# Loads of x and swapped copies of constants moved out of the opening block of a one-core MoE and attention kernel

**Trace summary.** How to read it: one execution, slowest core, us unless ns; L and a number is a source line. 1 busy time by engine, 2 the same in 40 slices (tenths; PEclk the granted TensorE clock), 3 DMA queues, 4 the chain that set the end, 5 groups by cost and what they waited for, 6 DMA issues and landing times. The chain is left out here.

```text
span 1885.6 us, 33081 instructions
## 1 busy us (share of the span) xinstructions
PE 1615.4 (86%) x11568; PEld 1085.3 (58%) x11568; DVE 1065.0 (56%) x1584; ACT 959.3 (51%) x1539; POOL 1054.0 (56%) x797
## 2 busy tenths in 40 slices
PE   4656997389999999999999999999999976919992
PEld 4445775256566556556556656656656646717771
DVE  5543665665665665665655565555565564616663
ACT  4544775354544544544544544544544544717771
POOL 2572666055665665665655665666566531754663
PEclk9987999579999999999999999999999985959996
DMA  8484772540010010010001001001001001225755
GB/s 233 112 253 156 226 230 95 144 153 30 29 49 26 29 44 33 29 46 29 29 28 49 26 29 49 26 31 48 27 29 48 26 31 50 92 92 178 228 198 142
DMA packets 107949, 160.30 MB, mean 85 GB/s; under 512 B 20452, under 2 KB 83305, under 8 KB 100096
## 3 DMA queue, kind: packets, MB, share of 16 engines
q1 hardware_dynamic: 97792, 141.08, 23.3%
q0 software_dynamic: 9984, 16.96, 2.7%
HBM read 82.59 MB, written 44.38 MB: 67 GB/s over the span
## 5 line engine op out<-in xcount | busy, mean ns | idle before, releaser
L1061 POOL TENSOR_TENSOR pacc<-pacc,Pr 128x768 f32<-128x768 f32 (+3 forms) x320 | 549.0, 1716 | 213.4 <-ACT Pr L1293 198.2
L1293 ACT ACTIVATE Pr<-sc 128x1024 f32<-128x1024 f32 (+1 forms) x322 | 243.6, 767 | 236.8 <-PE sc L1510 236.8
L1523 PE MATMUL zp<-Pr,Vs 128*64 128x512 f32 (+3 forms) x1536 | 290.1, 499 | 0.0
L1088 DVE TENSOR_REDUCE halves<-sc 128x2 f32<-128x1024 f32 (+1 forms) x192 | 209.0, 1088 | 141.7 <-PE sc L1482 87.2
L442 POOL DMA_INDIRECT expert_rows<-yall,ring x184 | 185.2, 1007 | 174.9 <-DVE yall L600 131.6
L571 DVE TENSOR_TENSOR act_l<-act_f,act_h 128x512 fp32r<-128x512 f32 x248 | 171.6, 692 | 156.2 <-ACT act_f L693 156.2
L43 POOL TENSOR_TENSOR pacc<-Pr,ones_g 128x1024 f32<-128x1024 f32 x64 | 121.3, 1895 | 203.5 <-ACT Pr L1293 203.5
L436 POOL DMA_INDIRECT sorted_rows<-rows,slot_i x128 | 133.4, 1042 | 125.1 <-DVE expert_i L559 86.8
L1523 PEld LDWEIGHTS zp<-Pr,Vs 128*64 128x64 f32 x1536 | 93.2, 136 | 145.5 <-issue 120.6
L692 ACT ACTIVATE act_h<-bank,wslot 128x512 fp32r<-128x512 f32 x184 | 127.0, 690 | 61.5 <-PE bank L786 61.4
L1495 PE MATMUL sc<-QH,KH 64*128 64x512 f32 (+3 forms) x644 | 125.6, 386 | 14.2 <-issue 7.0
(11 more groups left out here) (221 smaller groups left out, 3681.8 us busy)
## 6 DMA issues: line engine op xcount, KB each, us to landing
wslot<-split_weights SPq DMA_DIRECT2D x47, 1026.5 KB, 5.5
xbh<-xh_g SPq DMA_DIRECT2D x33, 512.0 KB, 3.0
xbl<-xl_g SPq DMA_DIRECT2D x33, 512.0 KB, 3.7
ring<-sorted_rows SPq DMA_DIRECT2D x46, 260.0 KB, 5.6
split_weights<-wslot SPq DMA_DIRECT2D x9, 1024.0 KB, 7.5
sorted_rows<-ring SPq DMA_DIRECT2D x4, 1495.0 KB, 12.4
sorted_rows<-empty SPq DMA_DIRECT2D x1, 5980.0 KB, 19.4
yall<-in_L_ffn_W SPq DMA_DIRECT2D x16, 256.0 KB, 6.7
```

The costliest lines, as they stand in the source:

```text
L1061: nc.gpsimd.tensor_tensor(old, old, new, ALU.add).then_inc(padd_ready, 1)
L1088: nc.vector.tensor_reduce(out, bank[:, :, 0:w], AX_X, ALU.max, negate=True).then_inc(wide_free, 1)
L1293: nc.scalar.activation(Pr[s % NPR][:, :, 0:w], banks_of(f"S{s}")[:, :, 0:w], ACT.Exp, scale=SCALE).then_inc(p_ready, 1)
L1523: last = mm(zp[h, q0 - CH * k:CH], Vs[turn // 2 % 2][:, kt, turn % 2 * P + a * C:turn % 2 * P + (a + 1) * C], Pr[s % NPR][:, a, 0:w], star ...
```

**Old kernel.**

| | before |
|---|---|
| time, median of three runs | 1885.53 us |
| time of the profiled execution | 1887.61 us |
| span of its profile | 1885.6 us |
| TensorE busy | 1615.4 us (86%) |
| VectorE busy | 1065.0 us (56%) |
| GpSimd busy | 1054.0 us (56%) |
| ScalarE busy | 959.3 us (51%) |
| mean granted TensorE clock | 0.934 |

**Reference program.**

```python
def ffn(h):                                   # 8 experts, top 2, F = 512, and a shared expert
    probs = softmax(h @ Wg)
    vals, idx = top_k(probs, 2)
    w = vals / (sum(vals) + 1e-9)
    out = sum over the 2 chosen e of  w_e * (silu(h @ W1[e] + b1[e]) @ W2[e] + b2[e])
    return out + 0.1 * (silu(h @ Ws1 + bs1) @ Ws2 + bs2)

x = x + 0.5 * ffn(layernorm(x))
x = x + causal_attention(layernorm(x))        # 16 heads of 64, then W_out and b_out
x = x + 0.5 * ffn(layernorm(x))
```

**Change tried.** The opening block's SyncE queue asks for the first quarter of x and for the gate only. The other three quarters are asked for at the head of the queue of the first feed-forward block, ahead of the raw expert weights. The four swapped copies are issued at the head of the attention's queue, ahead of its weights; the wait for the mask goes. On VectorE the statistics of the first two quarters stand in front of the split of the gate's weights.

```diff
--- before.py
+++ after.py
@@ -74,26 +74,24 @@
         return self.stack.enter_context(self.nc.semaphore(f"{name}_{self.n}"))
 
 
+def load_x(g, sp, x, q):
+
+    TC = g.resid.shape[1] // 4
+    at = slice(q * TC, (q + 1) * TC)
+    sp.dma_start(g.resid[:, at, :], x.rearrange("b (t p) d -> p (b t) d", p=P)[:, at, :]).then_inc(g.rows_loaded[q], 16)
+
+
 def load_constants(nc, g, x, wg):
 
     with ExitStack() as st:
         c = Ctx(nc, st)
-        zeroed, made, masked = (c.sem(x) for x in ("c_zeroed", "c_made", "c_mask"))
+        zeroed, made = (c.sem(x) for x in ("c_zeroed", "c_made"))
         block = st.enter_context(nc.Block())
-        T = g.resid.shape[1]
 
         @block.sync
         def _(sp):
-            TC = T // 4
+            load_x(g, sp, x, 0)
             sp.dma_start(g.wg_raw[:], wg).then_inc(g.wg_loaded, 16)
-            for q in range(4):
-                at = slice(q * TC, (q + 1) * TC)
-                sp.dma_start(g.resid[:, at, :], x.rearrange("b (t p) d -> p (b t) d", p=P)[:, at, :]).then_inc(g.rows_loaded[q], 16)
-            sp.wait_ge(masked, 1)
-            for to, source in ((g.ident_s, g.ident_b), (g.mask_s, g.mask)):
-                for a in range(2):
-                    sp.dma_start(to[a * (P // 2):(a + 1) * (P // 2), :],
-                                 source[(1 - a) * (P // 2):(2 - a) * (P // 2), :]).then_inc(g.swapped, 16)
 
         @block.vector
         def _(dve):
@@ -114,7 +112,7 @@
             nc.gpsimd.affine_select(out=g.ident_b[:], in_=g.ident_b[:], **diag)
 
             nc.gpsimd.affine_select(out=g.mask[:], in_=g.mask[:], compare_op=ALU.is_ge, fill=NEG,
-                                    base=0, pattern=[[-1, P]], channel_multiplier=1).then_inc(masked, 1)
+                                    base=0, pattern=[[-1, P]], channel_multiplier=1)
             E = g.rank.shape[1]
 
             nc.gpsimd.iota(g.rank_i[:], pattern=[[-1, E]], base=E, channel_multiplier=0).then_inc(made, 1)
@@ -322,6 +320,8 @@
         @block.sync
         def _(sp):
             if first:
+                for q in range(1, 4):
+                    load_x(g, sp, g.x, q)
                 for k in range(2):
                     weights.load(sp, order[k], raw[k], raw_loaded[k])
             weights.load_shared_biases(nc, sp, shared_bias, shared_bias_loaded)
@@ -474,12 +474,12 @@
                 nc.vector.tensor_tensor(g.xl[:, at], bank[q % 4][:], f32(g.xh[:, at]), ALU.subtract).then_inc(lo_ready, 1)
 
             nc.vector.memset(chosen[:, T, :], 0.0)
+            moments_of(0)
+            moments_of(1)
             dve.wait_ge(g.wg_loaded, 16)
             nc.vector.tensor_copy(wgs[:, 0, :], g.wg_raw[:]).then_inc(wg_split, 1)
             dve.wait_ge(wg_split, 1)
             nc.vector.tensor_tensor(wgs[:, 1, :], g.wg_raw[:], f32(wgs[:, 0, :]), ALU.subtract).then_inc(wg_split, 1)
-            moments_of(0)
-            moments_of(1)
             scales_of(0)
             moments_of(2)
             scales_of(1)
@@ -983,6 +983,9 @@
                     sp.dma_start(back_rows[q - 2][k], routes.results[r0:r0 + S, :].rearrange("(t p) d -> p t d", p=P)
                                  ).then_inc(g.rows_loaded[q], 16)
 
+            for to, source in ((g.ident_s, g.ident_b), (g.mask_s, g.mask)):
+                for a in range(2):
+                    sp.dma_start(to[a * C:(a + 1) * C, :], source[(1 - a) * C:(2 - a) * C, :]).then_inc(g.swapped, 16)
             weights(0)
             sp.dma_start(raw_v, wv.rearrange("d h c -> d (h c)")).then_inc(wv_loaded, 16)
             results(2)
@@ -1688,6 +1691,7 @@
 
         g.rows_loaded = [g.sem(f"rows_loaded{q}") for q in range(4)]
         g.wg_raw, g.wg_loaded = g.sb("wg_raw", [P, E]), g.sem("wg_loaded")
+        g.x = x
         load_constants(nc, g, x, Wg)
         weights = ExpertWeights(nc, g, W1, b1, W2, b2, Ws1, bs1, Ws2, bs2)
         routes = Routes(nc, g, B * S, E, D)
```

**After the run.** New time over old: 0.9976, so close to no change.

The kernel after took 1878.72 us, the median of 20 runs (1873.62 to 1885.29), against 1883.82 us of 20 runs of the kernel before beside them (1877.65 to 1888.19). The ratio is 0.9976, with a 95% interval of 0.9965 to 0.9987: by the ratio 4.5 us of 1883.82 us less, between 2.4 and 6.6 us (the two medians by themselves differ by 5.1 us).

What follows compares the result with a forecast made beforehand. Where the change acts, it saw no bound by work but a chain of latencies on one core in the first 60 us. 1885.5 - 4.7 (slots) + 0.5 (copies at the attention) = 1881.3 us, between 1878.0 and 1886.0 us.

Steps and rivals of the forecast that it cites:

- the mechanism: First 60 us: a chain of latencies on one core, nothing bound by work; the opening block waits for SyncE's issue.
- two terms of the sum: Whole kernel: 4.7 us gained up to the routing slots, 0.5 us cost of the copies at the attention's start.
- the end of the opening block: Opening block: without copies and three loads it ends near 4.7 us instead of 9.7 us, 5.0 us gained for all engines.
- The first normalization on ScalarE: Front, ScalarE: normalization starts near 11.5 us instead of 17.87 us.
- The second quarter of x: Front: asked for at 4.7 us, arrives at about 8.5 us, 1.4 us after VectorE is done with the first.
- the gain up to the slots: Front, up to the routing slots: 4.7 us gained.
- where VectorE meets GpSimd's work on the raw expert weights: Front: GpSimd splits the weights at about 13.5 us as before; VectorE's later steps meet that, so some gain comes back.
- The CAST that opens the split of the gate's weights: Front, VectorE: its 2.54 us beside a GpSimd memset no longer come first; the first quarter's statistics start at once.
- All of the front's gain was to pass through the scatter: Scatter after the slots: TensorE waited 23.4 us for its rows, so all 4.7 us pass through.
- The cost of the copies at the attention's start: Attention's start: 1.5 to 2.5 us of issue ahead of the weights, mostly fitting into slack; cost 0.5 us.
- The strongest way to slower: Attention's start: copies take 3.6 us, later work starts 5 us late, front gains 3 us: 1887.5 us; chance of slower 0.07.

**Why the prediction was right, and which term was off.**

The forecast was faster by 4.2 us, to 1881.3 us, with 1878.0 to 1886.0 us as its range. The time was 1878.72 us, and the ratio 0.9976 (0.9965 to 0.9987) is 4.5 us less. The direction was right and so was the mechanism; two terms of the sum were off.

The main cause is the end of the opening block. SyncE's issue of three loads and four copies that nobody there waited for ended at 9.03 us, while the last engine with real work, GpSimd, was done at 4.03 us; it kept every engine until 9.68 us. Without it they start the next block at 4.34 us, 5.34 us earlier, where 5.0 us had been forecast. The routing slots, the places of the rows in the order sorted by expert, which the scatter and the experts wait for, came 6.11 us earlier (53.20 instead of 59.31 us). Copies and loads are both needed for it, since the block ends with the last of them: with the copies moved alone the slots gained 3.87 us; with the copies left in the opening block and all else changed, 4.59 us; with copies and loads moved and the split of the gate's weights left in front of the statistics, 6.10 us.

The first normalization on ScalarE was forecast near 11.5 us instead of 17.87 us and came at 11.35 us. The second quarter of x was forecast to be there at 8.5 us, from a request at 4.7 us and 3.8 us from asking to use; it let VectorE go on at 8.42 us. That agreement is in part luck: it was asked for at 4.34 us and took 4.08 us, and the two differences nearly cancel.

The term that was mis-sized is the gain up to the slots: 4.7 us forecast, 6.11 us measured. The forecast had 6.4 us of gain at the first normalization and let 1.7 us of it come back where VectorE meets GpSimd's work on the raw expert weights. Of the 6.52 us measured at the first normalization only 0.41 us came back. VectorE and GpSimd do meet: in the kernel after, the scales of the second quarter, the last numbers that ScalarE needs to normalize it, are held for as long as GpSimd's copy runs and take 0.56 us instead of 0.17 us. In the kernel before, GpSimd's second operation, which ended at 17.81 us, had held those of the first quarter, 0.78 us. The loads of x ahead of the raw weights keep GpSimd's work late: with the loads put back in the opening block it came earlier, held the second scales for 2.27 us, and the slots came 1.17 us later.

The CAST that opens the split of the gate's weights, 2.54 us that the forecast counted as removed from the start of VectorE's work, was worth nothing in the end. With the split of the gate put back in front the CAST took 1.92 us again, but VectorE no longer waited for the second quarter, and the slots came at 53.21 us, level with the kernel after. The reordering counted only where the data were already there: with all loads in the opening block it was worth 1.07 us (55.44 against 54.37 us).

All of the front's gain was to pass through the scatter, and it did: TensorE waited 22.3 us for the sorted rows, 23.4 us before, and the rows were asked for 6.80 us earlier. The 0.69 us beyond the slots' gain arose within the scatter (90.88 us from the slots' end to the asking, 91.57 us before); over six profiled executions this distance went from 90.9 to 91.6 us, and its cause was not looked for.

The cost of the copies at the attention's start was forecast as 0.5 us and is nothing: from the block's first issue to the first projection it is 8.99 us with them and, with the copies put back in the opening block, 8.99 us without. The forecast had 1.5 to 2.5 us of issue for them; in the four executions that have them there it was 2.5 to 3.5 us, and the distance stayed at 8.98 to 8.99 us. In the kernel after the transposes did wait for the last copy, 0.3 us longer than ScalarE would have held them; VectorE's preparation ended later than that in any case and released the projection.

So the trace gives 6.8 us of lead at the attention's start, and the timed runs 4.5 us, with an interval that reaches to 6.6 us. That the sum of 4.2 us came so near to 4.5 us is therefore in part luck: its two terms were too careful by 1.9 us together, and the loss behind the attention's start was not in it. In the two profiled executions 1.7 us of the lead were gone at the end, 1.5 us of it at the three jumps of the attention's loop, whose turns took 117.2 us before and 118.7 us after. The attention's loop was not changed, and over six profiled executions these three turns took between 111.3 and 118.7 us together; so this loss is taken as spread between executions, which is argued and not shown by a run. With the time up to the slots and these three turns taken off, the spans of the kernels before and after differ by 0.5 us (1709.1 and 1708.6 us), and those of three of the four partly changed kernels lie at 1708.1 to 1708.3 us; the one with the copies moved alone has 1705.1 us, with no cause found. That the same holds for the medians of the timed runs was not shown. The kernel with the split left in front, whose slots come as early as those of the kernel after, took by its ratio 7.5 us less than the kernel before (4.5 to 10.8 us), so the times do not exclude a gain of 6 to 7 us either.

The strongest way to slower that had been named was that the copies take 3.6 us again and land late, so that weights, values and transposes start 5 us later, while the front gains only 3 us. Only the first of this came near: the copies took 3.0 us of issue in the kernel after. The weights and values behind them still landed in time, since from the first projection until 47.8 us after the block's first issue TensorE's waits ended within 0.3 us of the same distance from that issue in the kernel before, in the kernel after and with the copies put back.

**What to carry to other kernels.**

Here a block ended with its slowest queue, and issuing transfers was work of that queue. Requests whose data nobody needs in the block belong in a later block, ahead of its own requests only as far as somebody there has slack. Look for the step that the rest keeps a constant distance to (here the second quarter's scales, not the first normalization), and judge each part of a change by that step. Parts that shorten the same chain do not add: put in one after the other, copies, reordering and loads brought the slots forward by 3.87, 1.07 and 1.17 us, 6.11 us together; taken out of the finished change one at a time, they cost 1.52, 0.01 and 1.17 us.

**What the runs showed of the hardware.**

Two kinds of VectorE operations on a few columns were held for as long as a GpSimd operation ran. A CAST of 128x8 took 0.14 us with GpSimd idle and 2.54, 2.54 and 1.92 us beside a MEMSET, ending at 12.29, 8.28 and 6.97 us where the MEMSETs ended at 12.27, 8.26 and 6.94 us. A SCALAR_TENSOR_TENSOR of 128x8 took 0.17 us alone and 0.56, 0.78, 1.34 and 2.27 us beside TENSOR_TENSOR, ending 0.02 to 0.03 us after them. Others were not held: BATCH_NORM_STATS2 ran beside the same MEMSET at its usual 1.65 us for eight, and a RECIPROCAL of 128x8 took 0.17 us beside a TENSOR_TENSOR. The Trainium skill, "SBUF — State Buffer", section "SBUF: two separate sides", describes an exclusive lock on a port pair that VectorE and GpSimd share, held for the whole instruction by certain VectorE operations or by a GpSimd operation, so that "the other fully blocks"; for the CAST and the SCALAR_TENSOR_TENSOR the trace agrees to 0.03 us.

The turns in which the attention's loop jumped back took 36.5 to 41.0 us, 1.2 to 5.7 us more than the 35.3 us of the others, from one jump to the next and from one execution to the next. At the 18 jumps of the six executions TensorE stood without a recorded cause for 1.2 to 3.1 us; in the kernel before it was 1.18 us at the first jump, in a turn 1.2 us longer than the others, and 3.0 us at the second, in a turn 5.7 us longer. Where the rest of the time went was not looked for.

Between the request for the first sorted rows and the attention's start the six executions took 192.7 to 195.6 us, with the same work; the cause of that spread stays open.
